# A cross-attention stage on one Trainium2 core: queries projected two steps ahead and turned by a DMA transfer

## The chip, the core and the metric

The kernel runs on one core of a Trainium2 chip, as one program. The metric is the device time in microseconds (us). The engines are TensorE (PE in the profile), VectorE (DVE), ScalarE (ACT), GpSimd (POOL) and the queue of SyncE (SP), from which all DMA transfers are issued.

## What is computed

The kernel computes a small decoder block of two layers over 512 tokens of width 512 (2 sequences of 256): a quantised product and a quantised gated FFN, then a cross attention over 2 x 512 context rows, then a routed mixture of 16 experts and a shared FFN. The change touches the cross attention alone:

```python
q = (hidden @ q_proj_w.T).reshape(B, Q, 32, 128)        # 32 query heads
k = (ctx @ k_proj_w.T).reshape(B, KV, 8, 128)           # 8 key heads, 4 query heads share one
v = (ctx @ v_proj_w.T).reshape(B, KV, 8, 128)
q = w_q * (q * rsqrt(mean(q*q) + eps))                  # mean over the 128 of a head
k = w_k * (k * rsqrt(mean(k*k) + eps))
p = softmax(q @ k.T / sqrt(128) + mask)
out = (p @ v) @ o_proj_w.T
```

## The kernel before

Every 32-bit value that goes into a matmul is split in two 16-bit halves, a high one (rounded by ACT) and a low one (what is left, by DVE or POOL), and each product is three matmuls (high x high, high x low, low x high; L906, L907 and L908 in `product`).

Each engine has a program of its own, written by hand, and runs it in order; semaphores tie them together. The attention runs in 32 steps `u = 4*j + s`: `j` is one of 8 key heads with its group of 4 query heads, `s` one of 4 tiles of 128 tokens. A loop over `j` holds the four steps of a group. The kernel's steps carry these pieces, and each name is a function in the code:

- the query path: `q_unit` (PE, 12 matmuls of 512 columns into bank 4), `q_square` (ACT, L794), `q_mean` (DVE, L1542 and a small L1223), `q_pow` (POOL, L530, the power -1/2), `q_norm` (DVE, L1220 with `rk`), `q_transposes` (PE, L1100, four 128x128 transposes into bank 5), `q_high` (ACT, L581 with `nws`) and `q_low` (DVE, L1226 with `nws`);
- the scores: `scores` (PE, 12 matmuls, one bank a head), `score_min` (DVE, L1571, one a head: adds the mask, keeps the row's extreme in `mneg`), the exponential (ACT, L820), the reciprocal (DVE, L1591), the scaling by it (POOL, L540), `p_high` (ACT, L581), `p_low` (DVE, L1220);
- `turn_p` (SP, L341): four DMA transposes of the split probabilities, from `ph` to `pt`;
- `values` (PE, 12 matmuls), `o_high` (ACT), `o_low` (DVE), `project` (PE, 12 matmuls), `add_out` (DVE);
- the split of the next group's weights of both projections: two pieces a step, `tensor_scalar` (POOL, L518), `attention_high` (ACT), `tensor_tensor` (POOL, L521).

In step `u` the query path runs for `u + 1`. The order on DVE is q_mean(u+1), three score_min, q_norm(u+1), the fourth score_min, four reciprocals, add_out(u-2), q_low(u+1), four p_low, o_low(u-1). On PE it is q_unit(u+1), scores(u), project(u-2), q_transposes(u+1), values(u-1). On POOL the split of weights comes first, then q_pow(u+1), then the four scalings. On ACT the weights' pieces and q_square(u+1) stand ahead of the exponentials.

Of the kernel before, what the change touches and what calls it, by code (L numbers as in the profile page):

```python
# [12 lines left out]
P = 128  # L13
# [76 lines left out]
def block_kernel(nc, x, ctx, ctx_t, quant_par, ident_in, ffn_w, kv_w, mask, norm_w, wq, wo,  # L90
                 router_w, router_b, moe_w, moe_b, moe_b3, tri_in, out):
    es = ExitStack()
    with es:
# [53 lines left out]
        qt = [carve(116, (R, P), F16), carve(117, (R, P), F16)]  # L147
# [135 lines left out]
        def _(sp):  # L283
# [51 lines left out]
            def turn_p(j, s):  # L335
                u = 4 * j + s
                if not isinstance(j, int) or u >= 2:
                    sp_wait(a_o, u - 1)
                for h in range(R):
                    sp_wait(a_pl, 4 * u + h + 1)  # L340
                    sp.dma_start_transpose(pt[s % 2][:, :, h * P:(h + 1) * P],  # L341
                                           ph[:, h].rearrange("p a b -> p (a b)")).then_inc(a_tr[h], 16)
# [12 lines left out]
            load_o(1)  # L355
            turn_p(0, 0)
            four_turns(0)
            plain_loop(sp, 1, HK - 2, four_turns)
            four_turns(HK - 2, False)
# [5 lines left out]
            for st in range(1, 4):  # L365
                turn_p(HK - 1, st)
# [14 lines left out]
        def _(g):  # L381
# [126 lines left out]
            def attention_split(g_, part, half):  # L508
# [3 lines left out]
                for k in (2 * half, 2 * half + 1):  # L512
# [5 lines left out]
                    g.tensor_scalar(src, src, SW, 1.0, ALU.mult, ALU.mult).then_inc(aw_sc, 1)  # L518
                for k, src, lo, hi in pieces:
# [24 lines left out]
            attention_step(0, 0, False)  # L544
            for s in range(1, 5):
                attention_step(0, s)
            with g.Fori(1, HK - 1) as j:
                for s in range(1, 5):
                    attention_step(j, s)
            for s in range(1, 4):  # L550
# [28 lines left out]
        def _(a):  # L579
# [230 lines left out]
            def attention_step(j, s, split=True):  # L810
                u = 4 * j + s
                more = not isinstance(j, int) or u + 1 < HK * NT
# [16 lines left out]
            q_square(0)  # L829
            q_high(0)  # L830
            attention_step(0, 0, False)
            for s in range(1, 5):
                attention_step(0, s)
            with a.Fori(1, HK - 1) as j:
                for s in range(1, 5):
                    attention_step(j, s)
            for s in range(1, 4):
# [65 lines left out]
        def _(pe):  # L903
# [191 lines left out]
            def q_transposes(u):  # L1095
                pe.wait_ge(a_qn, u + 1)
                if not isinstance(u, int) or u >= 1:
                    pe.wait_ge(a_ql, u)
                for h in range(R):
                    mm = pe.transpose(bank(5)[:, h * P:(h + 1) * P], qn[:, 0, h * P:(h + 1) * P], ident[:, :])  # L1100
                mm.then_inc(a_qt, 1)
# [675 lines left out]
```

## Time and profile before

| | us |
|---|---|
| time, median of 3 runs (lowest, highest) | 931.34 (930.41, 931.68) |
| the profiled execution, its own time | 931.34 |
| its span in the trace | 929.5 |
| first score_min of the attention's first step starts at | 380.68 |
| first score_min of its last step starts at | 741.30 |

The span runs from the first to the last instruction; the 1.8 us between it and the time lie around the program. The attention fills the stretch from about 366 us to 762 us.

### The profile page before, as it was taken

Reading aid. Unit: us, or ns where it says so; the run is one execution under the profiler, and the core shown is the slowest. Engines: PE = TensorE matmul, PEld = TensorE weight load, DVE = VectorE, ACT = ScalarE, POOL = GpSimd, SP = SyncE. Lnnn points to the kernel's source line nnn. Section 1 sums busy time; section 2 is a strip of 40 time slices with the busy share of each in tenths; the row PEclk is TensorE's granted clock in tenths of the full one; section 3 lists DMA queues with packets and bytes.
Section 4 is the critical chain, followed back from the end, with each engine's and each line's share of the span. In section 5 each row is a group of like instructions: output and inputs, shape, how many; then the busy total and the mean of one; then the engine's idle time right before and its main releaser. Section 6 shows DMA issues by size and latency. Waiting matters only on the chain.

```text
span 929.5 us, 15108 instructions
## 1 busy us (share of the span) xinstructions
PE 750.4 (81%) x3482; PEld 350.8 (38%) x3483; DVE 705.3 (76%) x1432; ACT 531.2 (57%) x955; POOL 498.4 (54%) x472
## 2 busy tenths in 40 slices
PE   0579698786663195599999999999999758999997
PEld 0135344343231042244444444444444324444443
DVE  6976678798999845678888888888888657666666
ACT  3433457688755331567777777777777443555551
POOL 3943556543645300477777777777776240444441
PEclk9779889899896597999999999999999897999999
DMA  7210032121002003256666666666645630223311
GB/s 296 68 57 0 1 96 85 57 64 38 23 0 91 0 0 123 46 108 144 135 141 134 138 137 137 136 137 134 141 97 124 159 74 7 102 102 102 100 69 45
DMA packets 147599, 84.82 MB, mean 91 GB/s; under 512 B 137185, under 2 KB 137441, under 8 KB 144626
## 3 DMA queue, kind: packets, MB, share of 16 engines
q1 hardware_dynamic: 147570, 84.47, 35.4%
q8 instruction: 13, 0.21, 0.1%
q14 instruction: 16, 0.13, 0.0%
HBM read 49.85 MB, written 1.05 MB: 55 GB/s over the span
## 4 chain that ended last, share of the span: by engine, by line
PE 29%; DVE 24%; POOL 17%; issue 13%; ACT 7%; DMA 4%; DVEq 2%; SPq 1%; POOLq 1%; ACTq 1%
PE ps L906 9%; PE ps L907 9%; PE ps L908 9%; POOL arena L540 8%; POOL arena L518 6%; DVE arena L1226 4%; DVE arena L1571 3%; ACT arena L581 3%; DVE arena L1220 3%; DVE arena L1223 3%; DVE ss L1542 2%; ACT arena L820 2%; ACT arena L794 2%; DVE mm L1330 2%; DMA arena<-in_ctx_t 1%
## 5 line engine op out<-in xcount | busy, mean ns | idle before, releaser
L906 PE MATMUL ps<-arena 128*128 128x512 f16 (+1 forms) x988 | 386.4, 391 | 33.3 <-POOL arena L401 10.4
L907 PE MATMUL ps<-arena 128*128 128x512 f16 (+1 forms) x988 | 386.1, 391 | 0.0
L908 PE MATMUL ps<-arena 128*128 128x512 f16 (+1 forms) x988 | 384.8, 389 | 0.0
L581 ACT ACTIVATE arena<-arena 128x512 f32 (+5 forms) x383 | 258.7, 691 | 146.5 <-DVE arena L1226 33.1
L540 POOL TENSOR_SCALAR arena<-arena,rden 128x512 f32<-128x512 f32 x128 | 114.6, 895 | 90.9 <-DVE rden L1591 82.2
L906 PEld LDWEIGHTS ps<-arena 128*128 128x128 f16 (+1 forms) x988 | 99.2, 100 | 151.3 <-issue 31.7
L1226 DVE SCALAR_TENSOR_TENSOR arena<-ps,arena 128x512 f32<-128x512 f32 (+2 forms) x186 | 125.8, 702 | 37.1 <-ACT arena L581 28.8
L908 PEld LDWEIGHTS ps<-arena 128*128 128x128 f16 (+1 forms) x988 | 99.1, 100 | 124.0 <-issue 13.2
L907 PEld LDWEIGHTS ps<-arena 128*128 128x128 f16 (+1 forms) x988 | 99.0, 100 | 113.1 <-issue 11.1
L820 ACT ACTIVATE arena<-arena,mneg 128x512 f32<-128x512 f32 x128 | 91.3, 714 | 61.2 <-DVE mneg L1571 61.2
L1220 DVE TENSOR_TENSOR arena<-arena 128x512 f16<-128x512 f32 (+3 forms) x154 | 119.4, 807 | 8.4 <-ACT arena L581 7.9
L581 ACT ACTIVATE arena<-ps 128x512 f16<-128x512 f32 (+4 forms) x114 | 64.4, 587 | 63.2 <-PE ps L947 39.1
L556 POOL TENSOR_TENSOR arena<-arena 128x1024 f16<-128x1024 f16 (+1 forms) x18 | 38.4, 2132 | 103.3 <-ACT arena L581 103.3
L1571 DVE CUSTOM_DVE_ANT_0 arena<-ps,arena 128x512 f32<-128x512 f32 x128 | 82.8, 684 | 0.6
L521 POOL TENSOR_TENSOR arena<-arena 128x512 f32 (+1 forms) x64 | 74.2, 1179 | 0.8 <-ACT arena L581 0.2
L469 POOL TENSOR_TENSOR arena<-arena,dsi (+1 forms) x30 | 32.9, 1097 | 57.8 <-DVE dsi L1262 57.8
L518 POOL TENSOR_SCALAR arena<-arena 128x512 f32<-128x512 f32 x64 | 61.0, 966 | 3.9 <-DMA arena<-in_wq 1.6
L1226 DVE SCALAR_TENSOR_TENSOR arena<-ps,mbs,arena 128x512 f32<-128x512 f32 x36 | 27.0, 750 | 35.8 <-ACT arena L879 18.9
L1542 DVE TENSOR_REDUCE ss<-arena 128x4 f32<-128x512 f32 x32 | 21.9, 685 | 41.3 <-ACT arena L794 41.3
L581 ACT ACTIVATE arena<-ps,nws 128x512 f16<-128x512 f32 (+1 forms) x48 | 32.4, 675 | 33.6 <-PE ps L973 29.2
L997 PE MATMUL ps<-ident,arena 128*128 128x128 f32 x132 | 23.3, 304 | 33.4 <-POOL arena L477 16.9
L530 POOL TENSOR_TENSOR rk<-ss,nh 128x4 f32<-128x4 f32 x32 | 32.5, 1016 | 30.4 <-DVE ss L1223 27.6
(114 smaller groups left out, 778.8 us busy)
## 6 DMA issues: line engine op xcount, KB each, us to landing
arena<-in_moe_w SPq DMA_DIRECT2D x18, 768.0 KB, 4.4
arena<-in_ffn_w SPq DMA_DIRECT2D x33, 256.0 KB, 2.7
arena<-in_wq SPq DMA_DIRECT2D x8, 1024.0 KB, 5.2
arena<-in_wo SPq DMA_DIRECT2D x8, 1024.0 KB, 5.3
arena<-in_kv_w SPq DMA_DIRECT2D x4, 1024.0 KB, 4.9
arena<-in_ctx SPq DMA_DIRECT2D x1, 2048.0 KB, 9.1
arena<-in_ctx_t SPq DMA_DIRECT2D x1, 2048.0 KB, 13.5
arena<-arena SPq DMA_TRANSPOSE x128, 3.3
```

The costliest lines, as they stand in the source:

```text
L518: g.tensor_scalar(src, src, SW, 1.0, ALU.mult, ALU.mult).then_inc(aw_sc, 1)
L521: g.tensor_tensor(lo, src, hi, ALU.subtract).then_inc(aw_lo, 1)
L540: g.tensor_scalar(sc[:, h], sc[:, h], rden[:, h:h + 1], SP, ALU.mult, ALU.mult)\
L581: return a.activation(out_, in_, ACT.Copy, scale=scale, bias=bias)
L820: a.activation(sc[:, h], sc[:, h], ACT.Exp, bias=mneg[:, h:h + 1], scale=-1.0, accum_out=den[:, h:h + 1]).then_inc(a_e, 1)
L906: pe.matmul(out_, lhs[0], rhs[0], start=first, stop=False)
L907: pe.matmul(out_, lhs[0], rhs[1], start=False, stop=False)
L908: return pe.matmul(out_, lhs[1], rhs[0], start=False, stop=last)
L1220: return v.tensor_tensor(out_, x_, y_, op)
L1226: return v.scalar_tensor_tensor(out_, x_, s_, y_, o1, o2)
L1542: own.link(v.tensor_reduce(ss[:, 0], quarters(sqa[:, 0]), AX.X, ALU.add))
L1571: v.tensor_tensor_reduce(sc[:, h], bank(h), mk[:, t % 2], -1.0 / SXW, 3.0e38, ALU.add, ALU.min, mneg[:, h:h + 1]).then_inc(a_sm, 1)
```

## The change

The query path now runs two steps ahead (`u + 2`). The transposes on PE are gone: the normalised queries `qn` are split where they lie (`q_high` copies them to `qs[:, 0]`, `q_low` subtracts into `qs[:, 1]`), and one more DMA transpose a step (`turn_q`) turns both halves into `qt`, which has two buffers now. The norm weights of queries and keys are multiplied once and put into the keys, so the queries carry none. The steps have a new order on every engine, and the positions of the loads in SP's queue have moved.

```diff
+            def turn_q(u, odd):
+                if not isinstance(u, int) or u >= 2:
+                    sp_wait(a_s, 4 * (u - 1))
+                sp_wait(a_ql, u + 1)
+                sp.dma_start_transpose(qt[odd], qs.rearrange("p a b -> p (a b)")).then_inc(a_qt, 16)
...
-            def four_turns(j, more=True):
-                turn_p(j, 1)
-                turn_p(j, 2)
-                if more:
-                    load_q(j + 2)
-                turn_p(j, 3)
-                turn_p(j, 4)
-                if more:
-                    load_o(j + 2)
+            def turns(j, more_o=True, more_q=True, last=False):
+                for s in range(4):
+                    u = 4 * j + s
+                    turn_p(u, s % 2)
+                    if not last or s < 2:
+                        turn_q(u + 2, s % 2)
+                    if s == 0 and more_o:
+                        load_o(j + 1)
+                    if s == 2 and more_q:
+                        load_q(j + 2)
```

POOL, then ACT:

```diff
             def attention_step(j, s, split=True):
                 u = 4 * j + s
-                if split:
-                    attention_split(j + 1, (s - 1) // 2, (s - 1) % 2)
-                if not isinstance(j, int) or u + 1 < HK * NT:
-                    q_pow(u + 1)
                 for h in range(R):
                     wait_apart(g, a_rd, 4 * u + h + 1, (const_g, 2))
                     g.tensor_scalar(sc[:, h], sc[:, h], rden[:, h:h + 1], SP, ALU.mult, ALU.mult)\
                      .then_inc(a_p, 1)
+                if split:
+                    attention_split(j + 1, s // 2, s % 2, lambda: q_pow(u + 2))
+                elif u + 2 < HK * NT:
+                    q_pow(u + 2)
...
             def q_high(u):
-                a.wait_ge(a_qt, u + 1)
-                copy(qt[0], quarters(bank(5)), nws[:, 0:1]).then_inc(a_qh, 1)
+                a.wait_ge(a_qn, u + 1)
+                if not isinstance(u, int) or u >= 1:
+                    a.wait_ge(a_qt, 16 * u)
+                copy(qs[:, 0], qn[:, 0]).then_inc(a_qh, 1)
...
-                if split:
-                    for i in range(2):
-                        attention_high(j + 1, (s - 1) // 2, 2 * ((s - 1) % 2) + i)
-                if more:
-                    q_square(u + 1)
                 for h in range(R):
                     a.wait_ge(a_sm, 4 * u + h + 1)
                     a.activation(sc[:, h], sc[:, h], ACT.Exp, bias=mneg[:, h:h + 1], scale=-1.0,
                                  accum_out=den[:, h:h + 1]).then_inc(a_e, 1)
-                if more:
-                    q_high(u + 1)
                 for h in range(R):
                     p_high(u, h)
+                if more:
+                    q_square(u + 2)
+                if split:
+                    for i in range(2):
+                        attention_high(j + 1, s // 2, 2 * (s % 2) + i)
                 if not isinstance(j, int) or u >= 1:
                     o_high(u - 1)
+                if more:
+                    q_high(u + 2)
```

PE, then DVE:

```diff
             def scores(j, s):
                 u, grp, b = 4 * j + s, j + s // 4, s % 4 // 2
-                pe.wait_ge(a_ql, u + 1)
+                pe.wait_ge(a_qt, 16 * (u + 1))
...
-                if more:
-                    q_unit(j, s + 1)
                 scores(j, s)
                 if not isinstance(j, int) or u >= 2:
                     project(j, s - 2)
-                if more:
-                    q_transposes(u + 1)
+                if not isinstance(j, int) or u + 2 < HK * NT:
+                    q_unit(j, s + 2)
                 if not isinstance(j, int) or u >= 1:
                     values(j, s - 1)
...
             def q_low(u):
                 v.wait_ge(a_qh, u + 1)
-                stt(qt[1], quarters(bank(5)), nws[:, 0:1], qt[0], ALU.mult, ALU.subtract).then_inc(a_ql, 1)
+                tt(qs[:, 1], qn[:, 0], qs[:, 0], ALU.subtract).then_inc(a_ql, 1)
...
-                if more:
-                    q_mean(u + 1)
                 for h in range(R):
-                    if more and h == R - 1:
-                        q_norm(u + 1)
                     score_min(j, s, h)
...
-                if more:
-                    q_low(u + 1)
                 for h in range(R):
                     p_low(u, h)
+                if more:
+                    q_mean(u + 2)
+                    q_norm(u + 2)
                 if not isinstance(j, int) or u >= 1:
                     o_low(u - 1)
+                if more:
+                    q_low(u + 2)
```

On DVE, in a step of the first group, the rows before run from q_norm (the row with `rk`) past the last score_min (the two ISA rows), the reciprocals, add_out, q_low, the four p_low and o_low to q_mean:

```order
L1220 TENSOR_TENSOR arena<-ps,rk 128x512 [waits a_qt,a_rs]
L1571 ISA arena,mneg<-ps,arena 128x512 [waits a_s,a_pl]
L1571 ISA mneg 128x1
L1591 RECIPROCAL rden<-den 128x1 [waits a_p,a_e]
L1591 RECIPROCAL rden<-den 128x1 [waits a_e] x3
L1226 SCALAR_TENSOR_TENSOR arena<-ps,arena 128x512 [waits a_y]
L1226 SCALAR_TENSOR_TENSOR arena<-ps,nws,arena 128x512 [waits a_qh]
L1220 TENSOR_TENSOR arena<-arena 128x512 [waits a_ph] x4
L1226 SCALAR_TENSOR_TENSOR arena<-ps,arena 128x512 [waits a_oh]
L1542 TENSOR_REDUCE ss<-arena 128x4 [waits a_sq]
L1223 TENSOR_SCALAR ss<-ss 128x4 [waits own_v]
```

The same engine and step of the changed kernel, from the reciprocals to the next step's first score_min:

```order
L1586 RECIPROCAL rden<-den 128x1 [waits a_p,a_e]
L1586 RECIPROCAL rden<-den 128x1 [waits a_e] x3
L1225 SCALAR_TENSOR_TENSOR arena<-ps,arena 128x512 [waits a_y]
L1219 TENSOR_TENSOR arena<-arena 128x512 [waits a_ph] x4
L1541 TENSOR_REDUCE ss<-arena 128x4 [waits a_sq]
L1222 TENSOR_SCALAR ss<-ss 128x4 [waits own_v]
L1219 TENSOR_TENSOR arena<-ps,rk 128x512 [waits a_ql,a_rs]
L1225 SCALAR_TENSOR_TENSOR arena<-ps,arena 128x512 [waits a_oh]
L1219 TENSOR_TENSOR arena<-arena 128x512 [waits a_qh]
L1570 ISA arena,mneg<-ps,arena 128x512 [waits a_s,a_pl]
```

Before, three score_min stood between q_mean and q_norm, and five other instructions between q_norm and q_low. Now q_norm stands right behind q_mean, and only o_low stands between q_norm and q_low.

On POOL, one step before (the scalings of the probabilities, the weights' scaling, the weights' low halves, then q_pow):

```order
L540 TENSOR_SCALAR arena<-arena,rden 128x512 [waits a_rd] x4
L518 TENSOR_SCALAR arena<-arena 128x512 x2
L521 TENSOR_TENSOR arena<-arena 128x512 [waits aw_hi] x2
L530 TENSOR_TENSOR rk<-ss,nh 128x4 [waits a_ms]
```

And the changed kernel's:

```order
L544 TENSOR_SCALAR arena<-arena,rden 128x512 [waits a_rd] x4
L524 TENSOR_SCALAR arena<-arena 128x512 x2
L538 TENSOR_TENSOR rk<-ss,nh 128x4 [waits a_ms]
L529 TENSOR_TENSOR arena<-arena 128x512 [waits aw_hi] x2
```

q_pow has moved between the scaling of the weights and their low halves.

## Rows read from the trace of the kernel before

**Rows 1.** Waits between engines, 430 to 700 us: total us, times, longest.

```profile
DVE ss L1542 <- ACT arena L794: 26.4, 23, 1.2
...
PE ps L1100 <- DVE arena L1220: 12.6, 22, 0.6
```

**Rows 2.** Timeline of DVE in one step: start, duration, instruction, [idle before].

```profile
507.51 0.69 DVE L1571 CUSTOM_DVE_ANT_0 arena<-ps,arena 128x512 f32<-128x512 f32 x1
508.13 0.69 DVE L1571 CUSTOM_DVE_ANT_0 arena<-ps,arena 128x512 f32<-128x512 f32 x1
...
510.56 0.28 DVE L1591 RECIPROCAL rden<-den 128x1 f32<-128x1 f32 x3
...
515.46 0.86 DVE L1220 TENSOR_TENSOR arena<-arena 128x512 f16<-128x512 f32 x1 [0.16 <-ACT arena L581]
516.24 0.68 DVE L1226 SCALAR_TENSOR_TENSOR arena<-ps,arena 128x512 f16<-128x512 f32 x1
518.07 0.69 DVE L1542 TENSOR_REDUCE ss<-arena 128x4 f32<-128x512 f32 x1 [1.15 <-ACT arena L794]
...
519.09 0.69 DVE L1571 CUSTOM_DVE_ANT_0 arena<-ps,arena 128x512 f32<-128x512 f32 x1
```

**Rows 3.** Timeline of POOL in the same step.

```profile
510.89 3.88 POOL L540 TENSOR_SCALAR arena<-arena,rden 128x512 f32<-128x512 f32 x4 [2.32 <-DVE rden L1591]
514.85 1.95 POOL L518 TENSOR_SCALAR arena<-arena 128x512 f32<-128x512 f32 x2
```

**Rows 4.** Timeline of ACT in the same step.

```profile
514.80 0.63 ACT L581 ACTIVATE arena<-arena 128x512 f16<-128x512 f32 x1 [0.99 <-POOL arena L540]
...
517.46 0.58 ACT L794 ACTIVATE arena<-ps 128x512 f32<-128x512 f32 x1
```

**Rows 5.** Timeline of PE: transposes, first and last of a step's 48 matmuls.

```profile
510.09 0.66 PE L1100 MATMUL ps<-ident,arena 128*128 128x128 f32 x4 [0.57 <-DVE arena L1220]
510.58 0.38 PE L906 MATMUL ps<-arena 128*128 128x512 f16 x1
...
520.73 0.38 PE L908 MATMUL ps<-arena 128*128 x1
```

**Rows 6.** Timeline of DVE at the attention's start.

```profile
371.84 0.69 DVE L1542 TENSOR_REDUCE ss<-arena 128x4 f32<-128x512 f32 x1 [5.13 <-ACT arena L794]
...
373.85 0.69 DVE L1220 TENSOR_TENSOR arena<-ps,rk 128x512 f32<-128x512 f32 x1 [1.12 <-POOL rk L530]
...
379.88 0.69 DVE L1542 TENSOR_REDUCE ss<-arena 128x4 f32<-128x512 f32 x1 [2.66 <-ACT arena L794]
...
380.68 0.68 DVE L1571 CUSTOM_DVE_ANT_0 arena<-ps,arena 128x512 f32<-128x512 f32 x1
```

**Rows 7.** Durations of L540, min/median/max in ns; one stretched p_low.

```profile
L540 POOL TENSOR_SCALAR arena<-arena,rden x128: 691/692/1639, 384.0 to 746.3; 128x512 f32<-128x512 f32 x128
514.22 1.09 DVE L1220 TENSOR_TENSOR arena<-arena 128x512 f16<-128x512 f32 x1
```

**Rows 8.** DVE timeline: first score_min of steps 28 and 31.

```profile
704.54 0.69 DVE L1571 CUSTOM_DVE_ANT_0 arena<-ps,arena 128x512 f32<-128x512 f32 x1
...
741.30 0.68 DVE L1571 CUSTOM_DVE_ANT_0 arena<-ps,arena 128x512 f32<-128x512 f32 x1
```

**Rows 9.** Transposes: issue on SP's queue (ns), landing (us); SP's timeline, expert weights.

```profile
L341 SPq DMA_TRANSPOSE arena<-arena x128: 1231/1255/2756, 386.8 to 750.9; - x128
DMA to landing us min/median/max: 3.1/3.3/5.2
716.22 9.98 SPq L363 DMA_DIRECT2D arena<-in_moe_w  x3
```

**Rows 10.** Busy time by stretch: PE, PEld, DVE, ACT, POOL, granted clock, DMA, GB/s.

```profile
430.00:700.00 270.00, 256.83 (x1214) 118.43 (x1213) 222.32 (x512) 189.79 (x397) 205.75 (x211) 1.00 0.60 132
384.00:396.00 12.00, 6.47 (x30) 3.17 (x29) 8.43 (x21) 8.28 (x19) 9.42 (x10) 0.94 0.49 89
```

**Rows 11.** PE's timeline behind an idle of about 2 us.

```profile
749.91 0.39 PE L906 MATMUL ps<-arena 128*128 128x512 f16 x1 [2.11 <-DVE arena L1226]
```

More of the change, by code:

```diff
@@ L363, in _ @@
                 sp.dma_start(me_raw[:, e], moe_w[e]).then_inc(in_me, 16)
-            for st in range(1, 4):
-                turn_p(HK - 1, st)
+            turns(HK - 1, False, False, True)
             def expert_weights(e):
@@ L506, in _, with attention_split @@
             plain_loop(g, FT - 2, 2 * MT, v_low)
-            def attention_split(g_, part, half):
+            def attention_split(g_, part, half, between=None):
                 pieces = []
@@ L518, in attention_split @@
                     g.tensor_scalar(src, src, SW, 1.0, ALU.mult, ALU.mult).then_inc(aw_sc, 1)
+                if between:
+                    between()
                 for k, src, lo, hi in pieces:
@@ L541, in attention_step @@
                      .then_inc(a_p, 1)
+                if split:
+                    attention_split(j + 1, s // 2, s % 2, lambda: q_pow(u + 2))
+                elif u + 2 < HK * NT:
+                    q_pow(u + 2)
             q_pow(0)
-            attention_step(0, 0, False)
-            for s in range(1, 5):
+            q_pow(1)
+            for s in range(4):
                 attention_step(0, s)
             with g.Fori(1, HK - 1) as j:
-                for s in range(1, 5):
+                for s in range(4):
                     attention_step(j, s)
-            for s in range(1, 4):
+            for s in range(4):
                 attention_step(HK - 1, s, False)
@@ L821, in attention_step @@
                                  accum_out=den[:, h:h + 1]).then_inc(a_e, 1)
-                if more:
-                    q_high(u + 1)
                 for h in range(R):
                     p_high(u, h)
+                if more:
[3 more added lines that the diff above has]
+                        attention_high(j + 1, s // 2, 2 * (s % 2) + i)
                 if not isinstance(j, int) or u >= 1:
                     o_high(u - 1)
[L829 to L832, printed above, removed]
+                if more:
+                    q_high(u + 2)
+            for u in range(2):
+                q_square(u)
+                q_high(u)
+            for s in range(4):
                 attention_step(0, s)
             with a.Fori(1, HK - 1) as j:
-                for s in range(1, 5):
+                for s in range(4):
                     attention_step(j, s)
-            for s in range(1, 4):
+            for s in range(4):
                 attention_step(HK - 1, s, False)
@@ L1150, in _ @@
             q_unit(0, 0)
-            q_transposes(0)
-            for s in range(5):
+            q_unit(0, 1)
+            for s in range(4):
                 attention_step(0, s)
             with pe.Fori(1, HK - 1) as j:
-                for s in range(1, 5):
+                for s in range(4):
                     attention_step(j, s)
-            for s in range(1, 4):
+            for s in range(4):
                 attention_step(HK - 1, s)
@@ L1593, in attention_step @@
                     add_out(j, s - 2)
-                if more:
-                    q_low(u + 1)
                 for h in range(R):
                     p_low(u, h)
+                if more:
+                    q_mean(u + 2)
+                    q_norm(u + 2)
                 if not isinstance(j, int) or u >= 1:
                     o_low(u - 1)
-            q_mean(0)
-            q_norm(0)
-            q_low(0)
-            for s in range(5):
+                if more:
+                    q_low(u + 2)
+            for u in range(2):
+                q_mean(u)
+                q_norm(u)
+                q_low(u)
+            for s in range(4):
                 attention_step(0, s)
             def four_steps(j):
-                for s in range(1, 5):
+                for s in range(4):
                     attention_step(j, s)
             own.loop(1, HK - 1, 4, four_steps)
-            for s in range(1, 4):
+            for s in range(4):
                 attention_step(HK - 1, s)
```

42 lines of the change are left out of this document (17 added, 25 removed).

## The prediction

> **What bounds the kernel now.** I read the waits first, then one step of each engine's timeline, and looked for the loop of waits that closes in one step. PE is busy 256.8 of 270 us in the middle of the attention [rows 10], which looks like the bound. But its own waits are short: it waits for q_norm before the transposes 22 times, 0.6 us at most, while DVE's q_mean waits 1.2 us a step for ACT's q_square [rows 1]. The step is 11.58 us long (519.09 - 507.51, from the first score_min of one step to that of the next) [rows 2], and PE's 48 matmuls are issued 0.216 us apart ((520.73 - 510.58) / 47), so they need 10.36 us [rows 5]. With the transposes, which hold PE 0.49 us (510.58 - 510.09), it needs 10.85 us. So 0.73 us a step is lost somewhere else.
>
> The loop that fills 11.58 us runs over three engines. Take t = 0 at 507.51. The four score_min and q_norm end where the reciprocals start, 3.05 (510.56) [rows 2]. POOL starts to scale at 3.38 and ends 3.88 later, at 7.26; it goes on with two weight pieces and ends those at 9.29 (514.85 + 1.95) [rows 3]. ACT turns the second into 16 bits and then does q_square, 9.95 to 10.53 [rows 4]. DVE's q_mean starts at 10.56 and the next score_min at 11.58 [rows 2]. So q_square waits behind weight pieces, and those behind the scaling. The reader is to see that DVE and POOL set the pace, in the order in which their pieces stand, with PE close behind.
>
> **The change on PE.** The four transposes and their wait go: 32 steps x (11.58 - 10.36) = 39 us is the most that PE could give. It gives this only if all other engines can turn around in 10.36 us.
>
> **The change on DVE, and the new loop.** DVE runs in order, so its pieces from one first score_min to the next must fit in a step. The new order takes away the wait for q_square behind weight pieces, but it puts q_norm right behind q_mean, with only POOL's q_pow between, and q_low behind q_norm with o_low between [the rows in the part on the change]. Three waits then stand on DVE where work of the same step stood. From t = 0 at the first score_min:
>
> - four score_min, 0.61 apart (508.13 - 507.51) [rows 2]: 2.44;
> - from the first reciprocal to POOL's first scaling, 510.56 to 510.89 [rows 2, 3]: 0.33, so 2.77. The exponentials aren't late for this: with q_norm gone from among the score_min, ACT follows them closely, while POOL has four pieces to go through;
> - four scalings, 3.88 [rows 3]: 6.65;
> - ACT's fourth p_high and the start of the fourth p_low, from 514.77 to 515.46 [rows 3, 4, 2]: 0.69, so 7.34;
> - the fourth p_low until DVE is free, 515.46 to 516.24 [rows 2]: 0.78, so 8.12;
> - q_mean, q_pow on POOL and the start of q_norm: 371.84 to 373.85 at the attention's start [rows 6], 2.01, and 0.10 more for the small second half of q_mean beside a busy POOL: 10.23. DVE waits some 1.1 us of it;
> - q_norm 0.69 with its hand-over, ACT's q_high 0.63 with its: 1.38, so 11.61. o_low (0.61 of DVE's time) lies under q_high;
> - q_low. Before, it read PSUM and one tensor in SBUF; now it reads two in SBUF, as p_low does. The fourth p_low, of the same shape, held DVE for 0.78, a score_min, also 512 columns, for 0.61 [rows 2], and a p_low beside one of POOL's scalings took 1.09 [rows 7]. These are its bounds, 0.61 and 1.09. POOL's low halves of the weights now run beside q_low, so I take 0.90, between the last two: 12.5.
>
> So a step takes **12.5 us** instead of 11.58. q_square isn't in this loop any more: o_low of the step before ends at t = -0.3, project follows for 2.6 us and q_unit(u+2) for another 2.6, so to t = 4.9 on PE, and ACT is free at 7.3. q_pow isn't late either: POOL ends the weights' scaling at 6.65 + 1.95 = 8.6, and q_mean gives it its input at 9.1.
>
> The GPSIMD Engine Reference of the Trainium skill (section 1, Specifications) says that GpSimd's SBUF interfaces are shared with VectorE, with contention when a VectorE instruction has two SBUF inputs. By that rule q_low has become an instruction that collides, where it was not. The trace agrees for p_low: L540 takes 0.69 us in the median and 1.64 at most [rows 7]. With q_low free of it (0.61) a step would be 12.2 us, with it in full (1.09) 12.7.
>
> **What is hidden.** PE needs 10.36 of 12.5 us. It runs scores(u+1) early, then waits for o_low(u-1), to about t = 12, before project: some 2 us idle a step. The fifth transpose costs SP 1.25 us of issue and lands 3.3 us later [rows 9]; the scores need it near t = 7 of the step after, so 3 us of slack cover it, and without that cover its 3.3 us would stand ahead of the scores. SP's five issues take 6.3 of 12.5 us, and behind turn_q only the next turn_p is queued, 5 us later. Loads of weights are issued a step or more ahead of their first use. The weights in the keys cost two 1-column instructions once: nothing.
>
> **Start and end.** The first step needs the queries of step 1 done as well. Their q_mean starts at 379.88 [rows 6], about 0.5 earlier without the transposes: 379.4, and 2.1 + 1.4 + 0.8 later DVE reaches the first score_min: 383.7 instead of 380.68, +3.0. Steps 30 and 31 have no query path: from step 30 to 31 it is 8.12 + 0.61 = 8.7 us. The three loads of expert weights stand ahead of turn_p(28), each waiting for the one before. They held SP for 9.98 us [rows 9] ahead of turn_p(29), and steps 28 to 31 took 36.8 us before (741.30 - 704.54) [rows 8]. I allow 1 us for them now, since a step is longer than the hold.
>
> **The sum**, from the first score_min of step 0 to that of step 31. Before: 741.30 - 380.68 = 360.6. After: 3.0 + 30 x 12.5 + 8.7 + 1.0 = 387.7. What follows is the same. The difference is +27.1 us, on the profiled execution's 931.34, which is the median of the runs too: **958 us**.
>
> **Rivals.**
>
> A. *PE was the bound, and DVE fits.* This is the case on the other side, faster. It wants the collision of POOL and DVE gone. Then four scalings take 4 x 0.77 = 3.08 (the median of 0.69 [rows 7], with 0.08 between, as from 514.77 to 514.85 [rows 3]), p_low and q_low 0.61 each, q_mean to q_norm 2.01: a step is 2.44 + 0.33 + 3.08 + 0.69 + 0.61 + 2.01 + 1.38 + 0.61 = 11.15 us, and the time 931.3 - 360.6 + 3.0 + 30 x 11.15 + 9.7 = 918 us. It decides below (360.6 - 12.7) / 30 = 11.6 us a step. Against it: p_low starts 0.3 us earlier after the first reciprocal than before, so it meets POOL sooner, not later.
>
> B. *Half of that relief*: a step near 11.6 and the time within 0.2% of 931.
>
> C. *More collision*: 3.88 for four scalings holds 0.88 us beyond 4 x 0.69 and three gaps of 0.08, one scaling's stretch. A second one is stretched as much, and q_low to 1.09: 12.5 + 0.88 + 0.19 = 13.6 us a step, and 931.3 - 360.6 + 12.7 + 408 = 991 us. For it: the 0.3 us just named. Against it: the fourth p_low starts only after the last scaling, and p_low's pieces now have gaps.
>
> D. *PE's clock falls.* It was granted in full (1.00) while PE had no gap. Now PE is idle 2 us in each step. If more than 10 of the 48 matmuls ran at 1.2 GHz (0.22 us more each), PE would be the bound; with half of them a step is 10.36 + 24 x 0.216 + 2.1 = 17.6 us only if the idle stays, and 15.5 if it doesn't, a time of 1048. Against it: behind an idle of 2.11 us a matmul took 0.39 [rows 11], and the clock was 0.94 where PE was busy for 6.5 of 12 us [rows 10]. TensorE: Matmul & The Clock Gate of the Trainium skill (Why this matters for your kernels) warns of idle gaps between bursts of matmuls, which speaks for this case; the trace shows no loss at gaps of this size.
>
> **Chances.** Forecast 0.78, A 0.05, B 0.04, C 0.08, D 0.05. What a measurement here can tell from no change is about 0.2%, 1.9 us. Faster 0.06 (A, and 0.01 of B), same 0.02 (half of B), slower 0.92 (the forecast, C, D and the rest of B). The range takes steps from 12.1 us (q_low at its lower bound, and 0.1 off) to 13.0 (half of what C adds): 958.4 - 12 = 946 and 958.4 + 15 = 973. It leaves out A, B, D and most of C, which together are under 0.2.
>
> **What would show it.** In the changed profile DVE's first score_min of two steps lie 12.5 us apart; DVE waits for POOL's `rk` about 1.1 us before q_norm in each step, and for ACT before q_low little; PE waits near 2 us for o_low before project, at full clock; q_square no longer holds q_mean. The forecast is wrong if the time between two steps is under 11.8, or if PE's idle is gone or its matmuls lie 0.43 apart. The step most open to error is the length of POOL's four scalings beside p_low, then q_low.

## The result and the profile after

| | us |
|---|---|
| time after, median of 4 runs (lowest, highest) | 972.07 (971.76, 974.01) |
| time before, median of 4 runs (lowest, highest) | 930.88 (928.39, 931.68) |
| ratio, 95% interval | 1.0452 [1.0427, 1.0476] |
| span of the profiled execution after | 972.2 |

The change makes the kernel 4.5% slower, 41 us against the forecast 27. The median lies inside the range of 946 to 973, but only 1 us below its upper end, and the profiled execution (974.01) lies just outside.

The waits between engines of the changed kernel, from 430 to 700 us (total us, times, longest), answer to [rows 1]:

```profile
PE ps L916 <- DVE arena L1225: 29.2, 15, 2.9
DVE arena L1219 <- POOL rk L538: 24.3, 21, 1.2
DVE arena L1219 <- ACT arena L589: 22.8, 45, 1.2
```

q_square is gone from the list, and DVE's wait for q_pow's `rk` is new, 1.2 us in each step. PE, which waited 0.6 us at most, waits up to 2.9. One step on DVE's timeline, from the first score_min to the next step's, answers to [rows 2]:

```profile
513.42 0.68 DVE L1570 CUSTOM_DVE_ANT_0 arena<-ps,arena 128x512 f32<-128x512 f32 x1
...
515.87 0.21 DVE L1586 RECIPROCAL rden<-den 128x1 f32<-128x1 f32 x2
...
520.23 1.71 DVE L1219 TENSOR_TENSOR arena<-arena 128x512 f16<-128x512 f32 x2 [1.17 <-ACT arena L589]
521.86 0.67 DVE L1541 TENSOR_REDUCE ss<-arena 128x4 f32<-128x512 f32 x1
522.57 0.17 DVE L1222 TENSOR_SCALAR ss<-ss 128x4 f32<-128x4 f32 x1
523.87 0.69 DVE L1219 TENSOR_TENSOR arena<-ps,rk 128x512 f32<-128x512 f32 x1 [1.13 <-POOL rk L538]
524.48 0.68 DVE L1225 SCALAR_TENSOR_TENSOR arena<-ps,arena 128x512 f16<-128x512 f32 x1
525.34 1.28 DVE L1219 TENSOR_TENSOR arena<-arena 128x512 f16<-128x512 f32 x1 [0.18 <-ACT arena L589]
526.55 0.68 DVE L1570 CUSTOM_DVE_ANT_0 arena<-ps,arena 128x512 f32<-128x512 f32 x1
```

And POOL in the same step, as in [rows 3], with the weights' low halves behind q_pow:

```profile
516.20 4.12 POOL L544 TENSOR_SCALAR arena<-arena,rden 128x512 f32<-128x512 f32 x4 [3.24 <-DVE rden L1586]
520.40 2.01 POOL L524 TENSOR_SCALAR arena<-arena 128x512 f32<-128x512 f32 x2
522.82 1.02 POOL L538 TENSOR_TENSOR rk<-ss,nh 128x4 f32<-128x4 f32 x1 [0.41 <-DVE ss L1222]
523.81 2.26 POOL L529 TENSOR_TENSOR arena<-arena 128x512 f32 x2
```

The step is 526.55 - 513.42 = 13.13 us. It shows one chain: q_mean ends, DVE stands still while POOL does q_pow, then q_norm, then ACT's q_high under o_low, then q_low, which takes 1.28 us beside POOL's last piece. Term by term, against the forecast:

| from the first score_min | forecast | measured |
|---|---|---|
| four score_min, hand-over to POOL | 2.77 | 2.78 |
| four scalings | 3.88 | 4.12 |
| p_high, fourth p_low | 1.47 | 1.54 |
| q_mean, q_pow | 2.11 | 2.01 |
| q_norm, q_high, to q_low's start | 1.38 | 1.47 |
| q_low | 0.90 | 1.21 |
| the step | 12.5 | 13.13 |

The stretch of 430 to 700 us (columns as in [rows 10]) shows what it means for PE, and PE's timeline the waits:

```profile
430.00:700.00 270.00, 229.90 (x984) 98.80 (x982) 202.38 (x458) 170.07 (x354) 186.09 (x187) 0.94 0.66 141
```

```profile
512.24 0.39 PE L916 MATMUL ps<-arena 128*128 x1 [2.65 <-POOL arena L529]
525.22 0.61 PE L916 MATMUL ps<-arena 128*128 x1 [2.45 <-DVE arena L1225]
...
538.59 0.39 PE L916 MATMUL ps<-arena 128*128 x1 [1.20 <-DVE arena L1225]
```

These are the first matmuls of project in three steps. The profile puts the first wait down to POOL, but the low halves that this project reads were made a group earlier, and o_low ended at 512.04 (511.36 + 0.68), just before it: all three wait for o_low. PE is busy 229.9 us instead of 256.8, and its clock was granted at 0.94 instead of 1.00. Between 430 and 700 us there are eight stretches of 7 to 14 matmuls that lie 0.43 us apart instead of 0.216, the lower of the two clock levels; each begins right behind a gap or within 1.1 us of it. In the step that begins with the matmul at 525.22 there were 8, and the next gap was 1.20 us instead of 2.45. Over the last steps DVE's first score_min stand at these times (steps 28, 29, 30 and 31), as in [rows 8]:

```profile
748.45 0.68 DVE L1570 CUSTOM_DVE_ANT_0 arena<-ps,arena 128x512 f32<-128x512 f32 x1
760.37 0.68 DVE L1570 CUSTOM_DVE_ANT_0 arena<-ps,arena 128x512 f32<-128x512 f32 x1
775.69 0.68 DVE L1570 CUSTOM_DVE_ANT_0 arena<-ps,arena 128x512 f32<-128x512 f32 x1
784.17 0.68 DVE L1570 CUSTOM_DVE_ANT_0 arena<-ps,arena 128x512 f32<-128x512 f32 x1
```

And at the start, as in [rows 6]:

```profile
372.80 0.69 DVE L1541 TENSOR_REDUCE ss<-arena 128x4 f32<-128x512 f32 x1 [5.11 <-ACT arena L802]
...
384.36 0.68 DVE L1570 CUSTOM_DVE_ANT_0 arena<-ps,arena 128x512 f32<-128x512 f32 x1
```

So steps 0 to 27 took (748.45 - 384.36) / 28 = 13.00 us each in the mean (in the loop three of four took 13.13, the fourth 12.81), and the last three 11.92, 15.32 and 8.48.

### The profile page after: what moved, and what is told of

It reads as the page before. It is cut to its first block, busy times and chain, and to the rows that moved or that the text cites. A ratio compares the mean times of both kernels' runs of the same rounds, so it can differ in the third digit from the quotient of the medians.

```text
span 972.2 us, 15026 instructions
## 1 busy us (share of the span) xinstructions
PE 750.8 (77%) x3354; PEld 339.5 (35%) x3355; DVE 717.3 (74%) x1432; ACT 533.3 (55%) x955; POOL 504.0 (52%) x472
## 4 chain that ended last, share of the span: by engine, by line
PE 29%; DVE 22%; POOL 19%; issue 14%; ACT 8%; DMA 3%; DVEq 2%; SPq 1%; POOLq 1%; ACTq 0%
POOL arena L544 9%; PE ps L916 9%; PE ps L917 8%; PE ps L918 8%; POOL arena L524 5%; DVE arena L1225 4%; ACT arena L589 4%; DVE arena L1219 4%; DVE arena L1222 4%; ACT arena L825 4%; POOL rk L538 3%; DVE arena L1570 2%; DVE mm L1329 2%; DVE mm L1328 1%; PE ps L983 1%
## 5 line engine op out<-in xcount | busy, mean ns | idle before, releaser
L916 PE MATMUL ps<-arena 128*128 128x512 f16 (+1 forms) x988 | 394.3, 399 | 95.7 <-DVE arena L1225 45.5
L917 PE MATMUL ps<-arena 128*128 128x512 f16 (+1 forms) x988 | 392.5, 397 | 0.0
L918 PE MATMUL ps<-arena 128*128 128x512 f16 (+1 forms) x988 | 390.0, 395 | 0.0
L589 ACT ACTIVATE arena<-arena 128x512 f32 (+7 forms) x415 | 282.5, 687 | 192.6 <-POOL arena L544 40.4
L916 PEld LDWEIGHTS ps<-arena 128*128 128x128 f16 (+1 forms) x988 | 100.1, 101 | 233.8 <-issue 72.0
L544 POOL TENSOR_SCALAR arena<-arena,rden 128x512 f32<-128x512 f32 x128 | 118.8, 929 | 120.1 <-DVE rden L1586 111.3
L1219 DVE TENSOR_TENSOR arena<-arena 128x512 f16<-128x512 f32 (+4 forms) x186 | 153.3, 840 | 36.7 <-ACT arena L589 33.9
L918 PEld LDWEIGHTS ps<-arena 128*128 128x128 f16 (+1 forms) x988 | 100.5, 102 | 127.7 <-issue 21.4
L917 PEld LDWEIGHTS ps<-arena 128*128 128x128 f16 (+1 forms) x988 | 100.2, 101 | 116.2 <-issue 16.6
L1570 DVE CUSTOM_DVE_ANT_0 arena<-ps,arena 128x512 f32<-128x512 f32 x128 | 80.4, 680 | 0.0
L1219 DVE TENSOR_TENSOR arena<-ps,rk 128x512 f32<-128x512 f32 (+1 forms) x48 | 33.2, 691 | 45.1 <-POOL rk L538 36.8
L1225 DVE SCALAR_TENSOR_TENSOR arena<-arena 128x512 f16<-128x512 f32 (+2 forms) x40 | 37.0, 924 | 13.8 <-ACT arena L589 13.1
```

The costliest lines, as they stand in the source:

```text
L589: return a.activation(out_, in_, ACT.Copy, scale=scale, bias=bias)
L916: pe.matmul(out_, lhs[0], rhs[0], start=first, stop=False)
L917: pe.matmul(out_, lhs[0], rhs[1], start=False, stop=False)
L918: return pe.matmul(out_, lhs[1], rhs[0], start=False, stop=last)
L1219: return v.tensor_tensor(out_, x_, y_, op)
L1225: return v.scalar_tensor_tensor(out_, x_, s_, y_, o1, o2)
```

## The experiments

Ten kernels were run, in three groups, each group beside the kernel before on the same chip. The medians of before in the three groups were 930.99 (e1 to e4), 932.66 (e5 to e8) and 931.48 us (e9, e10).

| kernel | median us | ratio to before, 95% interval |
|---|---|---|
| the changed kernel | 972.07 | 1.0452 [1.0427, 1.0476] |
| e1, before, q_square first | 924.77 | 0.9934 [0.9910, 0.9959] |
| e8, e1 and q_pow ahead of the low halves | 910.41 | 0.9772 [0.9742, 0.9803] |
| e2, after, low halves on POOL cut short | 956.43 | 1.0263 [1.0231, 1.0295] |
| e3, after, 8 matmuls a step fewer | 974.89 | 1.0478 [1.0449, 1.0507] |
| e4, after, o_low between q_mean and q_norm | 975.32 | 1.0486 [1.0437, 1.0535] |
| e10, e4 and o_high first | 975.44 | 1.0445 [1.0395, 1.0496] |
| e7, after, query transposes twice | 977.53 | 1.0498 [1.0470, 1.0527] |
| e9, after, expert loads spread | 969.88 | 1.0393 [1.0345, 1.0440] |
| e5, after, q_mean early | 905.27 | 0.9712 [0.9685, 0.9740] |
| e6, e5 and expert loads spread | 897.77 | 0.9638 [0.9610, 0.9667] |

**Is it a chain, or an engine's work?** e4 moves o_low into the wait ahead of q_norm.

```diff
                 if more:
                     q_mean(u + 2)
-                    q_norm(u + 2)
                 if not isinstance(j, int) or u >= 1:
                     o_low(u - 1)
+                if more:
+                    q_norm(u + 2)
                 if more:
                     q_low(u + 2)
```

> The changed kernel, with o_low moved on DVE from behind q_norm to ahead of it, where DVE waits 1.13 us for q_pow. Theory (a chain of hand-overs q_mean, q_pow, q_norm, q_high, q_low, not DVE's busy time, makes the step): the wait ahead of q_norm falls to about 0.5 us, the one ahead of q_low grows from 0.18 to about 0.7, and the time stays at 972 within 3 us. Rival (DVE's busy time makes the step, and 0.6 us of it now goes into a wait): the step falls by 0.6 us, the time to 954.

The median is 975.32 us, 3.25 above the changed kernel's where 3 were allowed, and the interval covers that of the changed kernel; the step in the middle of the loop is the same, 13.13 us. But it is not so for the reason given. DVE's timeline in e4:

```profile
507.39 0.69 DVE L1225 SCALAR_TENSOR_TENSOR arena<-ps,arena 128x512 f16<-128x512 f32 x1 [0.95 <-ACT arena L589]
508.00 0.68 DVE L1219 TENSOR_TENSOR arena<-ps,rk 128x512 f32<-128x512 f32 x1
509.46 0.88 DVE L1219 TENSOR_TENSOR arena<-arena 128x512 f16<-128x512 f32 x1 [0.78 <-ACT arena L589]
```

o_low itself had to wait 0.95 us for o_high, which stood behind the weight pieces on ACT; q_pow was done when it ended. I had overlooked that queue. The two waits were 1.73 us together, 0.42 more than in the changed kernel, and q_low, which now stood later beside POOL's last piece, held DVE for 0.80 us (509.46 to 510.26) instead of 1.21. That the step came out the same is chance, and e4 decides nothing. e10 takes it away: it is e4 with `o_high(u - 1)` ahead of `attention_high` on ACT.

> The changed kernel with o_low between q_mean and q_norm on DVE and o_high ahead of the weight pieces on ScalarE, so that o_low's input is there in time. Theory (the chain of hand-overs makes the step, not DVE's busy time): DVE waits some 0.5 us for q_pow ahead of q_norm and 0.75 for q_high ahead of q_low, q_low meets GpSimd's low halves as before or a little less, and the step lies between 12.6 and 13.1 us, the time between 960 and 972. Rival (DVE's busy time makes the step, and the 0.6 us of o_low now lie in a wait): a step of 12.5 us or less, 955 or under.

```profile
507.48 1.71 DVE L1219 TENSOR_TENSOR arena<-arena 128x512 f16<-128x512 f32 x2 [1.17 <-ACT arena L589]
...
509.89 0.69 DVE L1225 SCALAR_TENSOR_TENSOR arena<-ps,arena 128x512 f16<-128x512 f32 x1
511.12 0.69 DVE L1219 TENSOR_TENSOR arena<-ps,rk 128x512 f32<-128x512 f32 x1 [0.54 <-POOL rk L538]
512.59 1.29 DVE L1219 TENSOR_TENSOR arena<-arena 128x512 f16<-128x512 f32 x1 [0.78 <-ACT arena L589]
```

Now the waits are 0.54 and 0.78 us, as forecast, where they were 1.13 and 0.18: their sum (1.32 and 1.31) has not moved, and neither has the step (the same DVE pair starts next at 520.62, 13.14 us later). The median is 3 us beyond the range of that expectation, and its ratio's interval covers that of the changed kernel. The 3 us are not in the loop: steps 0 to 27 took 13.02 us in the mean (13.00 in the changed kernel), but step 29 took 16.59 instead of 15.32. DVE was given work to do in its wait, and nothing was won, since the chain q_mean, q_pow, q_norm, q_high, q_low is as long as before.

**Is PE the bound?** e3 takes 8 of 48 matmuls out of each step, and leaves the low halves of the attention's output and of its weights out of project.

```diff
-                    mm = product(bank(7), [w[:, h] for w in ot], rhs, h == 0, h == R - 1)
+                    mm = pe.matmul(bank(7), ot[0][:, h], rhs[0], start=h == 0, stop=h == R - 1)
```

> The changed kernel, with one of the three matmuls of each product in project (the low halves of the attention's output and of its weights are left out): 8 of 48 matmuls a step less, 1.7 us of TensorE's time. Theory (DVE's loop sets the step): no change, 972 within 2 us, TensorE's wait 1.7 us longer. Rival (TensorE with its gaps and its lower clock is the bound): the step falls by up to 1.7 us, the time to 920.

The stretch of 430 to 700 us in e3:

```profile
430.00:700.00 270.00, 209.67 (x826) 86.82 (x827) 203.56 (x458) 169.74 (x352) 186.39 (x187) 0.89 0.64 138
```

PE is busy 20 us less, its clock is lower still (0.89), and the time is 974.9, 2.8 us above the changed kernel where 2 were allowed, and not below it. The steps 0 to 27 took 13.01 us in the mean, as before. PE and its clock do not set the step of the loop.

**What stretches q_low?** e2 leaves POOL's instructions for the low halves in place, but lets them do 8 columns, so the rest of those weights' low halves is left out of what is computed.

```diff
-                    g.tensor_tensor(lo, src, hi, ALU.subtract).then_inc(aw_lo, 1)
+                    if isinstance(g_, int) and g_ == 0:
+                        g.tensor_tensor(lo, src, hi, ALU.subtract).then_inc(aw_lo, 1)
+                    else:
+                        g.tensor_tensor(lo[:, 0:8], src[:, 0:8], hi[:, 0:8], ALU.subtract).then_inc(aw_lo, 1)
```

> The changed kernel, with GpSimd's low halves of the weights of groups 1 to 7 cut from 512 columns to 8 (so the low halves of those weights are left out of the computation). Theory (q_low is stretched because both its inputs lie in SBUF and GpSimd's two-input pieces run beside it): q_low falls from 1.28 to 0.69 us, the step from 13.12 to 12.5, the time from 972 to 955. Rival (q_low is slow by itself as a two-input piece, or TensorE's gaps set the pace): q_low stays near 1.28, and the time within 3 us of 972.

DVE's q_norm and q_low in e2:

```profile
516.61 0.69 DVE L1222 TENSOR_TENSOR arena<-ps,rk 128x512 f32<-128x512 f32 x1 [1.14 <-POOL rk L541]
...
518.07 0.69 DVE L1222 TENSOR_TENSOR arena<-arena 128x512 f16<-128x512 f32 x1 [0.18 <-ACT arena L592]
```

q_low takes 0.69 us, not 1.28, and the kernel 15.6 us less (17 were expected). Steps 0 to 27 took 12.43 us in the mean, 0.58 less, which is q_low's part: POOL's scalings took 0.94 us in the mean between 430 and 700 us in both kernels. So the stretch comes from POOL's two-input pieces beside it, and it costs 16 of the 41 us. The rest of the loss remains, with the wait for q_pow unchanged at 1.14 us.

**Does the fifth transpose cost anything?** e7 issues each query transpose twice, the second into spare memory, and its waits count both.

```diff
-                sp.dma_start_transpose(qt[odd], qs.rearrange("p a b -> p (a b)")).then_inc(a_qt, 16)
+                for dst in (qt[odd], spare):
+                    sp.dma_start_transpose(dst, qs.rearrange("p a b -> p (a b)")).then_inc(a_qt, 16)
```

> The changed kernel with each query transpose issued twice, the second into spare memory, and its waits set to both: six DMA transposes a step instead of five. Theory (the query transpose has some 3 us of slack): no change, 972 within 3 us. Rival (the queue of transposes is part of the loss): 1.25 us of issue more a step, up to 1012.

First score_min of two steps in e7:

```profile
500.10 0.68 DVE L1572 CUSTOM_DVE_ANT_0 arena<-ps,arena 128x512 f32<-128x512 f32 x1
...
513.24 0.68 DVE L1572 CUSTOM_DVE_ANT_0 arena<-ps,arena 128x512 f32<-128x512 f32 x1
```

The step is 13.14 us, as in the changed kernel (13.01 against 13.00 in the mean of steps 0 to 27): a sixth transpose costs the loop nothing, so the fifth is hidden there. The median is 5 us higher than the changed kernel's, more than the 3 expected, with intervals that just overlap. The traces show where time is added outside the loop: from the first q_mean to the first score_min 12.73 us instead of 11.56, where no attention step runs that could cover a transpose, and in step 29 17.17 us instead of 15.32. The first is of the size of the 1.25 us that one issue takes [rows 9]; the second varies from trace to trace, as the next experiment shows. The two profiled spans differ by only 1.8 us (974.0 against 972.2), partly because the execution profiled was the shortest of e7's four and the longest of the changed kernel's.

**The hold of SP's queue.** e9 spreads the three loads over the last group's steps.

```diff
+                    if last and s < ER:
+                        if s >= 1:
+                            sp.wait_ge(in_me, 16 * s)
+                        sp.dma_start(me_raw[:, s], moe_w[s]).then_inc(in_me, 16)
...
-            for e in range(ER):
-                if e >= 1:
-                    sp.wait_ge(in_me, 16 * e)
-                sp.dma_start(me_raw[:, e], moe_w[e]).then_inc(in_me, 16)
```

> The changed kernel with the three loads of expert weights alone spread over the last group's first three steps. Theory (the hold of SyncE's queue costs what step 29 shows, 15.3 us where about 12 were due, and the same loads later hold nothing): 3 us less than the changed kernel, 969. Rival (the hold costs nothing by itself): 972 within 1 us.

The first score_min of steps 29, 30 and 31 in e9:

```profile
757.42 0.68 DVE L1569 CUSTOM_DVE_ANT_0 arena<-ps,arena 128x512 f32<-128x512 f32 x1
...
769.30 0.68 DVE L1569 CUSTOM_DVE_ANT_0 arena<-ps,arena 128x512 f32<-128x512 f32 x1
...
777.78 0.68 DVE L1569 CUSTOM_DVE_ANT_0 arena<-ps,arena 128x512 f32<-128x512 f32 x1
```

Step 29 takes 11.88 us instead of 15.32, and step 30 8.48 as in the changed kernel. The hold cost 3.4 us in the trace; the medians differ by 2.2 us, and their intervals overlap, so by time alone this would be open.

Only a part of the 3.4 us is the hold itself. The first matmul behind PE's wait for a transpose in step 29, in the changed kernel and in e2:

```profile
768.54 0.58 PE L916 MATMUL ps<-arena 128*128 128x512 f16 x1 [3.47 <-DMA arena<-arena]
```

```profile
750.63 0.38 PE L919 MATMUL ps<-arena 128*128 128x512 f16 x1 [3.47 <-DMA arena<-arena]
```

The wait is the same. In e2 the clock stayed at full (granted 1.00 from 750 to 757 us), and step 29 took 13.28 us, 1.4 more than without the hold. In the changed kernel it fell (0.55 from 768 to 775 us), 14 matmuls lay 0.38 to 0.43 us apart, and step 29 took 15.32: 2.0 us more, which are the price of TensorE's clock. In the other traces with the hold and a step of 13 us (e3, e4, e7, e10) step 29 took 13.99 to 17.17 us.

**Undoing the loss.** e5 keeps the change's parts and gives the query path other places: it is pulled forward into the waits of DVE that stand before the last p_low.

```diff
-                for h in range(R):
+                for h in range(2):
                     p_low(u, h)
                 if more:
                     q_mean(u + 2)
+                for h in range(2, R):
+                    p_low(u, h)
+                if more:
                     q_norm(u + 2)
```

On ACT the order is two p_high, q_square, two p_high, o_high, q_high, the weight pieces; on POOL q_pow stands right behind the scalings. e6 is e5 with the loads of e9.

> The changed kernel with the query path pulled into DVE's waits: q_square between the second and third p_high on ScalarE, q_mean between the second and third p_low on DVE, q_pow right behind the four scalings on GpSimd, and o_high and q_high ahead of the two weight pieces on ScalarE. Theory (the step was the sum of the hand-overs q_mean, q_pow, q_norm, q_high, q_low behind the last p_low): q_mean and q_pow leave the loop, 2.0 us + 0.3 of q_low's stretch; the step falls from 13.1 to 10.8 us and the time to 972 - 28 x 2.2 = 908. Rival (the fifth transpose, or TensorE with gaps, sets the step behind DVE): the step stays above 12 us, the time above 940.

> As the kernel with q_mean early, and the three loads of expert weights spread, one behind each of the last group's first three steps, so that none holds the queue of SyncE ahead of a transpose. Theory (the hold made the step from 29 to 30 last 15.3 us where 12.5 were due): 3 us less than the kernel with q_mean early, 905. Rival (the hold was hidden by other waits, or the later loads delay the experts): the same time within 1 us, or more.

DVE's timeline in e6, from the last score_min of one step to that of the next, and the stretch of 430 to 680 us:

```profile
499.62 0.69 DVE L1571 CUSTOM_DVE_ANT_0 arena<-ps,arena 128x512 f32<-128x512 f32 x1
...
503.68 0.69 DVE L1542 TENSOR_REDUCE ss<-arena 128x4 f32<-128x512 f32 x1 [0.25 <-ACT arena L801]
...
504.62 1.46 DVE L1220 TENSOR_TENSOR arena<-arena 128x512 f16<-128x512 f32 x2
506.21 0.69 DVE L1220 TENSOR_TENSOR arena<-ps,rk 128x512 f32<-128x512 f32 x1
...
507.68 0.69 DVE L1220 TENSOR_TENSOR arena<-arena 128x512 f16<-128x512 f32 x1 [0.18 <-ACT arena L588]
...
510.22 0.69 DVE L1571 CUSTOM_DVE_ANT_0 arena<-ps,arena 128x512 f32<-128x512 f32 x1
```

```profile
430.00:680.00 250.00, 247.00 (x1139) 111.05 (x1138) 213.34 (x524) 192.63 (x404) 203.12 (x214) 1.00 0.82 171
```

No wait for q_pow is left, and q_low takes 0.69 us, since it ends before POOL's low halves begin. The step is 10.60 us (10.51 in the mean of steps 0 to 27), near PE's 10.36; PE is busy 247 of 250 us at full clock. The time is 905.3 us in e5 (908 was expected), and 897.8 in e6. The two medians differ by 7.5 us, where 3 were expected. PE's timeline in e5 shows the larger part:

```profile
700.91 0.58 PE L918 MATMUL ps<-arena 128*128 128x512 f16 x1 [5.26 <-DMA arena<-arena]
```

PE waited 5.26 us for a transpose behind the hold, its clock fell behind that wait as well, and step 29 took 16.51 us in e5 and 10.40 in e6: 6.1 us. The rest of the difference in the traces stands ahead of the first score_min, which the loads do not touch. e6 is the fastest kernel of this study, 3.6% faster than before. Not all of that is the change's: the kernel before pays for the same hold (its step 30 took 15.92 us, with PE waiting 5.89 us for a transpose), and no run spreads the loads there.

**What bounded the kernel before.** e1 swaps two pieces on ACT in the kernel before.

```diff
+                if more:
+                    q_square(u + 1)
                 if split:
                     for i in range(2):
                         attention_high(j + 1, (s - 1) // 2, 2 * ((s - 1) % 2) + i)
-                if more:
-                    q_square(u + 1)
```

> The kernel before with one change: on ScalarE q_square stands ahead of the two weight pieces, not behind them. Theory (the loop before ran over the scalings, the weights' pieces and q_square, 11.58 us, with TensorE's 10.85 close behind): DVE's wait of 1.15 us for q_square shrinks, the step falls to 10.9 us and the time to 931 - 28 x 0.7 = 912 us. Rival (TensorE was the bound before): no change, 931.

The reading that q_square stood in the loop was right, but only a third of the gain came: 6 us where 19 were expected, with a step of 11.22 us (from 507.62 to 518.84 at the fourth reciprocal; 11.31 in the mean of steps 0 to 27), not 10.9. DVE's timeline in e1:

```profile
512.93 0.67 DVE L1542 TENSOR_REDUCE ss<-arena 128x4 f32<-128x512 f32 x1
513.64 0.92 DVE L1223 TENSOR_SCALAR ss<-ss 128x4 f32<-128x4 f32 x1
...
516.66 0.69 DVE L1220 TENSOR_TENSOR arena<-ps,rk 128x512 f32<-128x512 f32 x1 [0.28 <-POOL rk L530]
```

The wait of 1.15 us for q_square is gone, but the small half of q_mean is stretched from 0.27 to 0.92, and q_norm waits 0.28 for q_pow, which stood behind the low halves on POOL. e8 puts q_pow ahead of them, with the `between` argument that the change brought.

> The kernel before with q_square ahead of the weight pieces on ScalarE and q_pow ahead of the weights' low halves on GpSimd. Theory (in the kernel with q_square alone moved, DVE waited 0.28 us for q_pow behind the low halves, and the small second half of q_mean was stretched to 0.92 beside them): both go, the step falls from 11.22 to 10.9 us, where TensorE's 10.85 is the bound, and the time to 925 - 9 = 916. Rival (TensorE or DVE's own work holds the step already): no change, 925 within 2 us.

```profile
509.05 0.69 DVE L1544 TENSOR_REDUCE ss<-arena 128x4 f32<-128x512 f32 x1 [0.34 <-ACT arena L796]
...
510.07 0.69 DVE L1573 CUSTOM_DVE_ANT_0 arena<-ps,arena 128x512 f32<-128x512 f32 x1
...
520.89 0.69 DVE L1573 CUSTOM_DVE_ANT_0 arena<-ps,arena 128x512 f32<-128x512 f32 x1
```

The step is 10.82 us, PE's work with its transposes (10.85 by [rows 5]), and the small half of q_mean takes 0.17 us. The time is 910.4 us, 6 less than the 916 expected: steps 0 to 27 took 10.85 us in the mean against e1's 11.31, a larger fall than the 0.3 that I had reckoned with. Two swaps in the old kernel give 2.3%, without the other parts of the change. So of e5's 2.9% most can be had with the transposes left on PE; e5 is 5 us ahead of e8, which is what queries two steps ahead and the DMA transpose are worth at the most careful order tried here.

## Why the prediction was right, and what it mis-sized

**The bound before.** That PE was not the bound, for all its 95%, is shown by e1 and e8: with PE's work unchanged, the step fell from 11.58 to 10.82 us. Two orders on other engines, ACT and POOL, had cost the 0.73 us.

**The new loop.** The forecast chain was found in the trace, each link with its wait. e10 shows that it is a chain and not DVE's work, and e5 that taking q_mean and q_pow out of it, together with an earlier q_high, gives the whole loss back and more. Rivals A and B (the loop fits) fell with a step of 13.13 us.

**The sizes.** The span grew by 42.7 us, the forecast was 27.1. Of the 15.6 between them, 28 steps x 0.50 us are 14.0, 1.0 stands at the end, 1.0 ahead of the attention, and the start took 0.3 less than forecast. The number came into the range by little: the step of 13.00 is the very edge from which the range was made. The mis-sized term is foremost q_low, taken as 0.90 and measured at 1.21, above the upper bound of 1.09 that I had read from a p_low beside a one-input scaling. POOL's pieces beside it were now two-input ones. e2 shows the collision as cause. The second term is the four scalings, 3.88 taken and 4.12 measured: p_low now starts 1.90 us behind the first reciprocal (517.77 - 515.87) where it started 2.29 behind (512.85 - 510.56), 0.4 sooner where rival C of the prediction had 0.3, and one scaling of the step took 1.77 us where the longest had taken 1.53. That p_low's earlier start is the cause is argued, not tested. In the mean over 430 to 700 us the excess is smaller, 0.94 us a scaling against 0.90. C's sizes for both terms together (13.6 us a step) were too large. The wait for q_pow, q_high and the score_min came out within 0.1 us.

**Start and end.** From the first q_mean to the first score_min it took 11.56 us instead of 8.84: the start cost 2.7 us (3.0 forecast), and 1.0 us more stands ahead of the attention, where the first q_mean is at 372.80 instead of 371.84. Both vary from trace to trace. The first q_mean stands between 370.7 and 374.2 us in the other traces, and in e2, e3 and e4, with the same code up to there, the first score_min came at 381.5 to 382.6 instead of 384.36. A part of that is TensorE's clock. PE's first matmul behind the first queries' transposition, in the changed kernel and in e3:

```profile
375.55 0.61 PE L916 MATMUL ps<-arena 128*128 128x512 f16 x1 [3.49 <-DVE arena L1219]
```

```profile
374.33 0.39 PE L916 MATMUL ps<-arena 128*128 128x512 f16 x1 [3.49 <-DVE arena L1219]
```

Behind the same wait the clock was granted at 0.72 from 375 to 381 us in the changed kernel and at 1.00 from 374 to 380 in e3, and e3 took 10.2 us from q_mean to score_min, 1.4 less. The profiled execution of the kernel before had the lower clock there too (0.72 from 374 to 380 us), while e1 and e8, with the same code at the start, took 7.5 us. So the start costs 2.7 us at either level.

Steps 28 to 31 took 35.7 us, 34.7 were forecast: step 28, without weights to split, was shorter than forecast, and step 29 was 3.4 us longer than without the hold of SP's queue (e9), where I had allowed 1; 2.0 of the 3.4 are the clock's, by the comparison with e2.

**What was to be hidden.** The fifth transpose is hidden in the loop (e7, the same step with six). PE's slack is real (e3). One reading in that part was off: the prediction lets o_low end at t = -0.3, while its own chain has q_norm start at 10.23 and o_low end some 1.2 us later, at t = -1.0, and the trace has it at -1.4 (525.16 against 526.55). It cost the forecast nothing, since PE has slack.

**Rival D, and luck.** The prediction wrote that PE would wait at full clock, and named matmuls 0.43 us apart as a sign of being wrong. PE was granted 0.94, and in eight places of the middle stretch 7 to 14 matmuls did lie 0.43 apart. TensorE: Matmul & The Clock Gate of the Trainium skill (Why this matters for your kernels) warns of idle gaps between bursts of matmuls; the trace agrees that the lower clock comes behind gaps, but not behind each of them. The forecast held because its other half did: it had reckoned that up to 10 slowed matmuls fit into PE's slack. Behind 8 of them a gap of 1.20 us was left (538.59). Behind 14, from 590.82 us on, none was left, and the step still took 12.84 us. So the lower clock cost the loop nothing, but there was less room than the 2 us of the prediction suggest. In step 29 it cost 2.0 us.

## What to carry to other kernels

With engines that run in order, look for the chain that closes in one step, not for the busiest engine: PE at 95% was not the bound before, and after the change DVE, through which the chain ran, was idle for a quarter of the time. When a chain of small hand-overs (here a mean, a power and a norm over three engines) is moved, its pieces need other work between them on the waiting engine, and that work must itself be off the chain: e10 filled a wait and won nothing, e5 put the chain's first pieces into waits that were there already and won 67 us against the changed kernel. Count what a piece has beside it in its new place as well: q_low's price doubled by what stood beside it. And set a rearranged kernel against the old one with its own orders mended, too: e8 shows that two swaps alone give most of what e5 gives.

## What the runs showed of the hardware

- A 128x512 TENSOR_TENSOR of DVE with both inputs in SBUF took 0.69 us alone and 1.28 beside POOL's TENSOR_TENSOR of the same size, which wasn't stretched itself (2.26 us for two, as before). The GPSIMD Engine Reference of the Trainium skill (section 1, Specifications) names this contention, and the runs agree. Beside POOL's TENSOR_SCALAR it took up to 1.09 us [rows 7], and one of POOL's scalings up to 1.77.
- A TENSOR_SCALAR of DVE over four columns took 0.17 us beside an idle POOL (e8) and 0.92 beside POOL's TENSOR_TENSOR (e1).
- The length of a gap did not decide TensorE's clock. Behind a wait of 3.47 us it was granted at 1.00 in e2 and at 0.55 in the changed kernel, behind 3.49 us at 1.00 in e3 and at 0.72 in the changed kernel, and within one trace the first matmul took 0.39 us behind 2.65 us and 0.61 behind 2.45. In the kernel before, a matmul behind 2.11 us took 0.39 [rows 11].
